# Attention columns from a 130-column projection and edge columns from row sums, in a four-layer graph kernel on one Trainium2 core

**Trace summary.** The page is one execution under the profiler, slowest core; times in us unless marked ns, Lnnn a source line. Parts: engine busy times, 40 slices in busy tenths (PEclk is TensorE's granted clock), DMA queues, the critical chain, the costliest instruction groups (busy, mean ns, idle before and its releaser), DMA issues.

```text
span 1043.6 us, 17071 instructions
## 1 busy us (share of the span) xinstructions
PE 964.0 (92%) x5206; PEld 794.6 (76%) x5206; DVE 856.7 (82%) x2706; ACT 708.4 (68%) x1367; POOL 100.6 (10%) x100
## 2 busy tenths in 40 slices
PE   4999999999999999999987889999999999998772
PEld 3888888888888888888864578888888888887652
DVE  5788888888888888888887659888888999986653
ACT  3666666666666666666654658888888888886544
POOL 0000000000000000000001011111222222222100
PEclk9999999999999999999998999999999999999986
DMA  8000010000000000000000000000000000000000
GB/s 327 1 0 0 0 31 11 0 1 0 20 21 0 0 0 20 31 1 0 0 0 21 11 11 11 22 20 20 20 20 20 20 20 20 20 10 11 11 10 21
DMA packets 8525, 20.42 MB, mean 20 GB/s; under 512 B 944, under 2 KB 944, under 8 KB 7984
## 3 DMA queue, kind: packets, MB, share of 16 engines
q1 hardware_dynamic: 8496, 20.06, 5.2%
HBM read 11.67 MB, written 4.19 MB: 15 GB/s over the span
## 4 chain that ended last, share of the span: by engine, by line
PE 58%; issue 16%; ACT 13%; DVE 9%; POOL 3%; DMA 1%; ACTq 0%; POOLq 0%; DVEq 0%; SPq 0%
PE bank L327 7%; PE bank L328 7%; PE bank L330 7%; PE bank L359 5%; PE bank L361 5%; PE bank L360 5%; PE bank L335 4%; PE bank L320 3%; PE bank L322 3%; PE bank L321 3%; ACT edge L692 3%; ACT scaled L685 2%; DVE x2N L837 1%; PE bank L416 1%; PE bank L535 1%
## 5 line engine op out<-in xcount | busy, mean ns | idle before, releaser
L327 PE MATMUL bank<-adjT_hi,hN 128*128 128x512 f32 x384 | 157.9, 411 | 11.1 <-DVE adjT_lo L724 11.1
L328 PE MATMUL bank<-adjT_lo,hN 128*128 128x512 f32 x384 | 151.2, 394 | 0.0
L1081 POOL TENSOR_TENSOR rstd<-var_eps,minus_half 128x4 f32<-128x4 f32 x64 | 66.7, 1042 | 777.4 <-DVE var_eps L815 777.4
L577 ACT ACTIVATE work<-bank,bias_r 128x512 f32<-128x512 f32 x80 | 55.2, 690 | 108.2 <-PE bank L361 108.2
L330 PE MATMUL bank<-adjT_hi,hN 128*128 128x512 f32 x384 | 103.1, 390 | 0.0
L327 PEld LDWEIGHTS bank<-adjT_hi,hN 128*128 128x128 f32 x384 | 73.2, 191 | 29.5 <-issue 14.7
L328 PEld LDWEIGHTS bank<-adjT_lo,hN 128*128 128x128 f32 x384 | 73.1, 190 | 18.7 <-issue 3.9
L548 ACT ACTIVATE mT_hi<-bank 128x512 fp32r<-128x512 f32 x80 | 47.9, 599 | 57.0 <-PE bank L330 57.0
L330 PEld LDWEIGHTS bank<-adjT_hi,hN 128*128 128x128 f32 x384 | 72.4, 188 | 15.2
L535 PEld LDWEIGHTS bank<-yN,edge 128*128 128x128 f32 x512 | 63.0, 204 | 27.4 <-ACT yN L698 27.4
L535 PE MATMUL bank<-yN,edge 128*128 128x128 f32 x512 | 66.0, 291 | 15.4 <-ACT yN L698 15.0
(11 more groups left out here) (170 smaller groups left out, 2434.6 us busy)
## 6 DMA issues: line engine op xcount, KB each, us to landing
state<-x_tr SPq DMA_DIRECT2D x16, 256.0 KB, 2.7
x1N<-x_all SPq DMA_DIRECT2D x16, 256.0 KB, 2.3
out<-x_all SPq DMA_DIRECT2D x16, 256.0 KB, 2.0
x_all<-x_nat SPq DMA_DIRECT2D x3, 1024.0 KB, 14.9
adjT<-adj_tr SPq DMA_DIRECT2D x2, 512.0 KB, 5.7
edge<-adj_nat SPq DMA_DIRECT2D x1, 1024.0 KB, 11.1
x_all<-x_nat SPq DMA_DIRECT2D x1, 768.0 KB, 8.8
work<-temp_pack SPq DMA_DIRECT2D x1, 512.0 KB, 9.1
```

The source lines that it names most:

```text
L327: mm(psum, xN_hi[:, j, :], aT_hi[:, j, :], start=(j == 0), stop=False)
L328: mm(psum, xN_hi[:, j, :], aT_lo[:, j, :], start=False, stop=False)
L1081: nc.gpsimd.tensor_tensor(rstd[i][:, :], var_eps[i][:, :], minus_half[:, :], ALU.pow).then_inc(rstd_ready[i], 1)
```

**Starting point.**

| what | value |
|---|---|
| median of 3 runs | 1047.35 us (1047.34 to 1050.47) |
| profiled execution, its own time | 1045.44 us |
| its span | 1043.6 us |
| busy over the span: PE, PEld, DVE, ACT, POOL | 92%, 76%, 82%, 68%, 10% |
| e_rstd in the chain of waits, one tick and the next | 782.95 and 809.14 us |
| first and last transpose of x1N (start) | 553.6 and 924.7 us |

**Reference program.**

```python
# x: (16, 512, 128); adj: (512, 512); every layer: x = layernorm(x + layer(x))
def L0(h, adj, ...):              # gated graph network, 5 steps
    m = adj @ h; av = concat([m, m])
    u3 = h @ u3.T + u3_b
    z = sigmoid(av @ w3.T + w3_b + u3); r = sigmoid(av @ w4.T + w4_b + u3)
    hv = tanh(av @ w5.T + w5_b + (r * h) @ u5.T + u5_b)
    return (1 - z) * h + z * hv
def L1(x, adj, W, a_src, a_dst):  # graph attention
    h = x @ W
    e = leaky_relu((h @ a_src)[:, None] + (h @ a_dst)[None, :], 0.2)
    e = where(adj + eye == 0, -1e9, e)
    return elu(softmax(e, axis=-1) @ h)
def L2(x, adj, weight):           # powers of adj, two equal sets of them
    x1 = adj @ x; x2 = adj @ x1; x3 = adj @ x2
    return sum_k [x, x1, x2, x3, x1, x2, x3][k] @ weight[:, :, k]
def L3(x, a, gamma=adj, beta=adj):
    e = (x @ a_i)[:, None] + (x @ a_j)[None, :]
    e = (e - mean(e)) * rsqrt(var(e) + 1e-14) * gamma + beta   # over all 512 x 512
    alpha = softmax(leaky(e, 0.2), axis=rows)
    return sigmoid(alpha @ x)
```

**Change tried.**

- L1: the weight gets two more columns, W a_src and W a_dst, so the projection gives both attention terms beside the features (130 columns). The fourth tile's result goes to bank B1. The column of a_dst terms is spread along the rows by transposes of a broadcast column; the own terms are read from the projected tile. The row-sum reductions of x1N and the 128x512 matmul for the a_dst row go.
- L3: both columns (x a_i and x a_j) come from row-sum reductions of x3N, the row from transposes of a broadcast column, mean and variance from a matmul with a matrix of 1/512 and a few small operations. x3N is no longer transposed.
- L2: the identity is added to the weight of x, so that the PSUM result already holds the residual; the norm reads PSUM.
- x3N is kept doubled, so that sigmoid(v) = (tanh(v/2) + 1) / 2 needs no second pass: constants drop out in the norm.
- x3N and gatN have two buffers each, taken in turn; the loop's body is therefore two ticks, and more ticks are written out ahead of it.
- The lists of all engines have a new order and new lags.

```diff
@@ -100,11 +100,13 @@
         edge = wide("edge", [NT, N])
-        x1N, x1T, gatN = wide("x1N", [NT, D]), wide("x1T", [N]), wide("gatN", [NT, D])
+        x1N, x1T = wide("x1N", [NT, D]), wide("x1T", [N])
         ex, rl, x2pre = wide("ex", [NT, D]), wide("rl", [NT, D]), wide("x2pre", [NT, D])
         x2T, uT, gN = wide("x2T", [N]), wide("uT", [N]), wide("gN", [NT, D])
-        x2N, x3pre = wide("x2N", [NT, D]), wide("x3pre", [NT, D])
-        x3N, x3T, scaled = wide("x3N", [NT, D]), wide("x3T", [N]), wide("scaled", [2, N])
+        x2N = wide("x2N", [NT, D])
+        scaled = wide("scaled", [2, N])
+        x3N = [work[:, i].rearrange("p (t d) -> p t d", t=NT) for i in (8, 9)]
+        gatN = [tile(f"gatN{i}", [NT, D + 2]) for i in range(2)]
         yN, sgN, x4pre = wide("yN", [NT, D]), wide("sgN", [NT, D]), wide("x4pre", [NT, D])
...
             group_steps(GROUPS - 1, final=True)
         LAG = 4
+        turn = [0]
+
+        def of_graph(pair):
+
+            return pair[turn[0]]
         def ticks(eng, order):
-            def tick(t):
+            def tick(t, odd):
                 for stage, lag, *args in order:
                     b = t - lag
                     if not isinstance(b, int) or 0 <= b < B:
+                        turn[0] = (odd + lag) % 2
                         stage(b, *args)
-            for t in range(LAG + 1):
-                tick(t)
-            with eng.Fori(LAG + 1, B, 1) as t:
-                tick(t)
-            for t in range(B, B + LAG):
-                tick(t)
+            deepest = max(lag for stage, lag, *args in order)
+            first = deepest + 3 + (B - deepest - 3) % 2
+            for t in range(first):
+                tick(t, t % 2)
+            with eng.Fori(first, B, 2) as t:
+                tick(t, first % 2)
+                tick(t + 1, (first + 1) % 2)
+            for t in range(B, B + deepest):
+                tick(t, t % 2)
         block = ctx.enter_context(nc.Block())
...
@@ -423,19 +432,24 @@
             def x1_turn(b):
                 wait(pe, x1_moved, 16 * b + 16)
+                wait(pe, u_copied, b - 2)
+                transposes(B1, flat_(x1N)).then_inc(x1_turned, 1)
+
+            def near_row(b):
+
+                wait(pe, projection_copied, b + 1)
                 wait(pe, probs_copied, b * NT)
-                transposes(A2, flat_(x1N)).then_inc(x1_turned, 1)
-
-            def near_row(b):
-
-                wait(pe, x1_copied, b + 1)
-                mm(A2[:, :], wa_dst_rows[:, :], x1T[:, :], start=True, stop=True).then_inc(near_ready, 1)
+                for t in range(NT):
+                    last = nc.tensor.transpose(A2[:, t * P:(t + 1) * P],
+                                               of_graph(gatN)[:, t, D + 1:D + 2].to_broadcast([P, P]), ident)
+                last.then_inc(near_ready, 1)
             def project(b):
                 wait(pe, x1_copied, b + 1)
-                for t in range(NT):
-                    last = mm(A1[:, t * D:(t + 1) * D], x1T[:, t * P:(t + 1) * P], k["w_gat"],
-                            start=True, stop=True)
+                wait(pe, probs_copied, b * NT - 1)
+                for t in range(NT):
+                    psum = A1[:, t * (D + 2):(t + 1) * (D + 2)] if t < NT - 1 else B1[:, 0:D + 2]
+                    last = mm(psum, x1T[:, t * P:(t + 1) * P], w_ext[:, :], start=True, stop=True)
                 last.then_inc(projection_ready, 1)
             def prob_turn(j):
...
@@ -473,19 +487,22 @@
             def x2_turn(b):
                 wait(pe, norm_done[1], b + 1)
+                wait(pe, norm_done[2], b)
                 transposes(B0, flat_(x2N)).then_inc(x2_turned, 1)
             def once(b):
                 wait(pe, x2_hi_ready, b + 1)
                 wait(pe, x2_lo_ready, b + 1)
-                wait(pe, x3_copied, b)
+                wait(pe, u_copied, b)
+                wait(pe, projection_copied, min(b + 3, B) if isinstance(b, int) else b + 3)
                 by_adj(B1[:, :], x2N_hi, x2N_lo, adjT_hi, adjT_lo).then_inc(u_ready, 1)
             def weigh(b):
                 wait(pe, x2_copied, b + 1)
                 wait(pe, u_copied, b + 1)
+                wait(pe, norm_done[2], b)
                 for t in range(NT):
                     psum = (B2, B0)[t // 2][:, (t % 2) * 2 * D:(t % 2 + 1) * 2 * D]
...
@@ -508,25 +525,26 @@
                 last.then_inc(y_ready, 1)
-            def x3_turn(b):
-                wait(pe, norm_done[2], b + 1)
-                transposes(B1, flat_(x3N)).then_inc(x3_turned, 1)
-
-            def pair_mixed(b):
-
-                wait(pe, x3_copied, b + 1)
+            def pair_means(b):
+
+                wait(pe, pq_cols_ready, b + 1)
                 wait(pe, tanh_ready, b)
-                mm(C0[:, :], a_ij_rows[:, :], x3T[:, :], start=True, stop=True).then_inc(pq_ready, 1)
+                mm(C0[:, 0:2 * NT], mean_of[:, :], pq_cols[:, :, :].rearrange("p t k -> p (t k)"), start=True,
+                   stop=True).then_inc(pair_means_ready, 1)
             def pair_row(b):
-                wait(pe, x3_copied, b + 1)
+                wait(pe, pq_cols_ready, b + 1)
                 wait(pe, normed_ready, b * NT)
-                mm(C1[:, :], a_i_rows[:, :], x3T[:, :], start=True, stop=True).then_inc(p_ready, 1)
+                for t in range(NT):
+                    last = nc.tensor.transpose(C1[:, t * P:(t + 1) * P],
+                                               pq_cols[:, t, 0:1].to_broadcast([P, P]), ident)
+                last.then_inc(p_ready, 1)
             def pair_sums(b):
-                wait(pe, pair_moments_ready, b + 1)
-                mm(C0[:, 0:2], halves[:, :], e_mom[:, :], start=True, stop=True).then_inc(pair_sums_ready, 1)
+                wait(pe, pair_squares_ready, b + 1)
+                mm(C0[:, 2 * NT:2 * NT + 1], mean_of[:, :], pq_squares[:, :], start=True,
+                   stop=True).then_inc(pair_sums_ready, 1)
             def gather(b):
                 wait(pe, shares_ready, b + 1)
@@ -536,10 +554,10 @@
                                   start=(j == 0), stop=(j == NT - 1))
                 last.then_inc(gathered_ready, 1)
-            ticks(pe, ((twice, 3), (x1_turn, 0), (attend, 1, 0), (near_row, 0), (gather, 4), (attend, 1, 1),
-                  (attend, 1, 2), (attend, 1, 3), (x2_turn, 2), (x3_turn, 3), (project, 0),
-                  (adj_square, 0), (pair_mixed, 3), (once, 2), (pair_sums, 3), (pair_row, 3),
-                  (prob_turns, 0), (weigh, 2), (prob_turn_2, 0), (prob_turn_3, 0)))
+            ticks(pe, ((x2_turn, 4), (adj_square, 2), (x1_turn, 1), (pair_means, 5), (pair_row, 5),
+                   (pair_sums, 5), (weigh, 4), (prob_turns, 2), (prob_turn_2, 2), (twice, 4),
+                   (prob_turn_3, 2), (project, 1), (attend, 2, 0), (attend, 2, 1),
+                   (attend, 2, 2), (near_row, 1), (attend, 2, 3), (gather, 5), (once, 3)))
         @block.scalar
...
@@ -616,11 +634,15 @@
             def x1_cols(b):
                 wait(act, x1_turned, b + 1)
-                copy(x1T[:, :], A2[:, :]).then_inc(x1_copied, 1)
+                wait(act, projection_ready, b)
+                copy(x1T[:, :], B1[:, :]).then_inc(x1_copied, 1)
             def projected(b):
                 wait(act, projection_ready, b + 1)
-                copy(gatN[:, :, :], tiles(A1)).then_inc(projection_copied, 1)
+                wait(act, attended_ready, b - 1)
+                copy(of_graph(gatN)[:, 0:NT - 1, :],
+                     A1[:, 0:(NT - 1) * (D + 2)].rearrange("p (t d) -> p t d", t=NT - 1))
+                copy(of_graph(gatN)[:, NT - 1, :], B1[:, 0:D + 2]).then_inc(projection_copied, 1)
             def line_exps(b, t):
                 if t == 0:
...
@@ -652,14 +675,17 @@
             def x2_high(b):
                 wait(act, norm_done[1], b + 1)
+                wait(act, u_ready, b)
                 copy(x2N_hi, x2N[:, :, :]).then_inc(x2_hi_ready, 1)
             def x2_cols(b):
                 wait(act, x2_turned, b + 1)
+                wait(act, g_ready, b)
                 copy(x2T[:, :], B0[:, :]).then_inc(x2_copied, 1)
...
@@ -695,23 +717,21 @@
             def shares(b):
                 wait(act, column_inv_ready, b + 1)
                 for j in range(NT):
-                    last = nc.scalar.activation(yN[:, j, :], x3N[:, j, :], ACT.Copy, scale=col_inv[:, j:j + 1])
+                    last = nc.scalar.activation(yN[:, j, :], of_graph(x3N)[:, j, :], ACT.Copy, scale=col_inv[:, j:j + 1])
                 last.then_inc(shares_ready, 1)
             def sigmoid(b):
                 wait(act, gathered_ready, b + 1)
                 wait(act, x4pre_ready, b + 1)
-                nc.scalar.activation(sgN[:, :, :], tiles(C0), ACT.Tanh, scale=0.5).then_inc(tanh_ready, 1)
-                wait(act, tanh_ready, b + 1)
-                nc.scalar.activation(sgN[:, :, :], sgN[:, :, :], ACT.Copy, scale=0.5,
-                    bias=0.5).then_inc(sigmoid_ready, 1)
-
```

(172 more changed lines are left out.)

41 lines of the change are left out of this document (19 added, 22 removed).

**After the run.** New time over old: 0.9741, so faster.

The changed kernel takes 1021.38 us (median of 4 runs, 1019.07 to 1023.81) against 1048.27 us: ratio 0.9741, 95% interval 0.9712 to 0.9769. The time lies in the range and near the predicted 1025 us. The span of the profiled executions fell from 1043.6 to 1022.0 us, by 21.6 us; the medians lie 26.9 us apart, since the profiled execution of the changed kernel was its slowest (1023.81 us) and that of the kernel before took 1045.44 us.

A forecast was written before the change was run, and what follows sets the result against it. TensorE was taken to bound the second stage's 26.2 us tick; a 24.3 us tick saves 25 us over about 13 full ticks, the ends cost some 5 us, ramp ticks return a little: 1025 us, range 1005 to 1041.

The forecast's parts named there:

- TensorE's sum: Second stage, per graph: 3.97 us of matmuls and transposes go, transposes and a small matmul come; net about -2.4 of 25.2 us.
- All three must shrink: Second-stage tick: TensorE bounds it, but the chain also passes VectorE and ScalarE; floors about 22.8, 22.5 and 21 us.
- the second limit: Second-stage tick: VectorE, about -1 us of 23.5, stands at 22.5 us beside TensorE's 22.8.
- The predicted tick: Second stage: tick of 24.3 us instead of 26.2, 1.9 us saved on about 13 full ticks, 25 us.
- The gaps that the prediction kept for VectorE: Second-stage tick: VectorE stands beside TensorE at 22.5 us of work and keeps its gaps; no separate size given.
- VectorE's small chain: Second stage: pair_sums waits for a chain of VectorE operations, only four transposes between; three small operations added, estimated 0.5 us.
- The rival: Bank B1's hand-overs leave TensorE waiting 4 us a tick: tick 27 us, time 1062 us; chance of slower 0.08.
- The extra half tick at the ends: Ends of the second stage: each graph's path grows by about half a tick, costing some 5 us.

**Why the prediction was right, and what it missed.**

**The main cause.** The prediction said that TensorE's work bounds the tick of the second stage (26.2 us), that the work of VectorE and ScalarE must shrink too, and that the tick would be 24.3 us. In an ordinary tick the time fell from 26.20 to 23.45 us, and this over fifteen ticks is the gain, about 39 us (15 times 26.13 less 23.53, the means); about half of it, 20 us, was lost again at the loop's jumps. Two things had to come together. TensorE's busy time per tick fell from 25.26 to 22.93 us, and under the new order and lags the tick follows TensorE's work, where in the old order waits between the engines held it. Neither does it alone: with the three broadcast matmuls cut to a quarter in the old order TensorE had 1.79 us less to do and the tick fell by only 0.57 us, to 25.63 (1035.2 us); in the new kernel with three matmuls put back (2.24 us more for TensorE) the tick was 2.12 us longer, 25.57 us (1060.4 us in all, with the long ticks at the jumps). So at nearly equal TensorE work, 25.26 and 25.17 us, everything else that was changed was worth 0.6 us, and TensorE's work was worth its full length only under the new order.

**TensorE's sum was right.** Forecast were 2.4 us less of 25.2; measured were 2.33. The transposes of broadcast columns cost 0.60 to 0.63 us a set, for which 0.66 stood in the sum, and the small matmul for the means 0.4 us, for which 0.2 stood there without a row.

**"All three must shrink" was half right.** That less work for TensorE alone would not do is shown; that less work for VectorE too would help is not. The prediction added up busy times and set VectorE at 22.5 us as the second limit. VectorE measured 22.31 us (forecast -1, measured -1.26) and ScalarE 21.42 (forecast -1, measured -0.8). But with VectorE's work cut by 1.6 us in the old order, beside the small matmuls, the tick did not move at all (25.63 us both times) with no engine over 92% busy. What held it, by the chain of waits, was a circle: ScalarE's last edge exponential, VectorE's column inverse, x3pre, moments, x2N, scores and shifts, then ScalarE's own list round again. Busy shares cannot show that. It was not confirmed by an experiment: the one run that took work out of this circle closed a longer one. That the circle is the bound is therefore read, and only that waits and not work held the tick is shown.

**The predicted tick was mis-sized, 24.3 us against 23.45.** So the 25 us that ordinary ticks were to save came out as 39 over fifteen. The gaps that the prediction kept for VectorE, and for the matmul of squares that follows VectorE's small chain, were nearly hidden: in three ticks TensorE waited 0.8 us for that chain, and 1.0 us for the row sums ahead of it. The rival, that TensorE waits 4 us a tick since bank B1 serves three users in turn, fell away too: its wait for the copy that frees the bank was 0.7 us in three ticks.

**The extra half tick at the ends (5 us) did not come.** GpSimd's e_rstd, which comes once a tick, came 3.7 us earlier the first time, and the stretch behind the last one was 0.9 us longer.

**Missed altogether: the jump back of the loop, about 20 us.** That the total, 1021.4 us, came out near 1025 is luck: this loss, which the prediction did not have, made up for a gain in the ordinary ticks and the ends that it had put too low. With all ticks written out the changed kernel took 1000.6 us, below the predicted range (1005 to 1041). The loop was in the diff, with a body of two ticks where there had been one, and the prediction put no time on it.

**Why the jump is dear.** Behind each jump VectorE stood still for 3.0 to 3.1 us and, a few instructions on, for another 1.0 to 1.2 us, with nothing that it waited for from another engine. At the first jump TensorE ran dry for 4.1 us, and its granted clock was then 0.50 for about 5.3 us of work, so each jump cost some 6 to 7 us. A two-tick body alone is not the cause: the kernel before with one took 1049.3 us, no slower. Its place is. Ninety tiny instructions at the start of VectorE's program, which move the body from instruction 1115 to 1205, brought the changed kernel to 1003.9 us. And 166 at the start of the program of the old kernel with the two-tick loop, which move its body from 1205 to 1371 (256 behind 1115), gave it the same stops, 2.95 and 1.27 us, and 1061.6 us.

The queue that the profile names as one for instructions shows that code was fetched. In 140 us with three jumps it moved 14 packets of 8 KB in the changed kernel and none with the 90 instructions ahead; in 150 us of the old kernel's two-tick loop it moved 12 with the 166 instructions ahead and none without. In the dear place the body is brought anew in every round, in the other it is not. Bringing code ahead of need is not dear in itself: with all ticks written out the queue moved 29 packets over the whole run, and no tick was long. The Trainium skill, "Runtime: NRT & Kernel Launch", section on instruction fetch mechanics, says that instructions come in blocks of 256, that most engines hold two blocks, and that a taken branch to a block that is no longer held stalls. The traces agree with the stall and the fetch. They do not tell why one place is dear and the other is not: counted from the start of the program, the bodies of 285 and 290 instructions lie in two blocks of 256 at all three places, and yet at two of these (1115 and 1371) they stall.

**What stays open.** At which places a body of this length is dear stays open: two places modulo 256 were tried (91 dear, 181 not), and no trace shows where in the loaded program a block begins. The 0.6 us that the rest of the change brings, and the freedom from the old order's waits, were not divided between the new order and lags, the second buffers and the dropped work. One part was tried alone: the norm reading PSUM, in the old order with small matmuls, made the tick 0.71 us longer (1050.1 us, one run); by the chain of waits, because the transposes of x2N then wait until the banks are free of x3N's norm. That this part pays in the new order, where these transposes stand at the head of the next tick, is argued and was not tried.

**What to carry to other kernels.**

In a pipeline over several engines, look in the chain of waits for the circle that closes a tick before you price work by busy sums. Here 1.6 us less work outside it changed the tick by nothing, and an addition taken out of it closed a longer one, since PSUM banks were held longer for that. Compare single ticks and not only totals, by one instruction that comes once a tick; an average would have shown 24.9 us here and hidden twelve ticks of 23.5 and three of 30. When a loop's body grows, look behind the jump for an engine whose idle time the profile puts down to "issue", and for packets on the instruction queues in every round. If both are there, write the ticks out or move the body.

**What the runs showed of the hardware.**

- A jump back stopped VectorE for 3.0 and then 1.0 to 1.2 us, or for 0.4 us, with the same body, by its place in the program: 1021.4 against 1003.9 us with 90 more instructions ahead.
- Where the jump was dear an instruction queue (q14) moved packets of 8 KB in every round, 14 in 140 us; where it was not, none.
- An fp32 matmul of 128x512, 1.1 us as the rows of busy time give it, added only 0.75 us of busy time in a full list (2.24 us for three). Busy times of neighbours overlap: in the kernel before, one that began at 726.26 us and took 1.08 us had the next begin at 726.78.
- In the changed kernel VectorE's 128x128 tensor_scalar took 403 ns from PSUM against 342 from SBUF, and bn_stats 285 against 278.
